# The product with V of four heads, cut into two runs of 16 matrix products on either side of a score product and a transposition

## The chip, the cores and the metric

The kernel runs on one core of a Trainium2 chip. The metric is the device time of one execution in microseconds. Five engines work side by side, each through its own list of instructions in order: TensorE (PE in the profile, its weight loads PEld), VectorE (DVE), ScalarE (ACT), GpSimd (POOL) and SyncE (SP), which issues the DMAs. They wait for one another by semaphores, which the program names.

## The reference

One layer of a transformer: differential attention with 16 heads of 32 features, and a feed-forward part with ternary weights, each followed by the residual and a layer norm. Batch 2, 1024 tokens, 512 features, all float32.

```python
attn1 = jax.nn.softmax(jnp.einsum('bhqd,bhkd->bhqk', q1, k1) / scale, axis=-1)
attn2 = jax.nn.softmax(jnp.einsum('bhqd,bhkd->bhqk', q2, k2) / scale, axis=-1)
lam = lambda_param.reshape(1, NUM_HEADS, 1, 1)
out = jnp.einsum('bhqk,bhkd->bhqd', attn1 - lam * attn2, v)
out = out.transpose(0, 2, 1, 3).reshape(B, S, D_MODEL)
...
x = _layernorm(x + out @ o_w.T)
h1 = jnp.einsum('bsd,hd->bsh', x, w1q)
h3 = jnp.einsum('bsd,hd->bsh', x, w3q)
g = jax.nn.silu(h1) * h3
x = _layernorm(x + jnp.einsum('bsh,dh->bsd', g, w2q))
```

## The kernel before, in words

The attention is cut into 256 units. A unit n is one head with 128 queries against all 1024 keys, for both softmaxes (a = 0 and 1). Four units in a row are four heads of one group with the same queries. The order of the work is written out by hand: every engine runs a loop over u = 0 ... 263, and in step u works on several units at once.

In step u TensorE does, for a = 0 and then a = 1:

1. `scores(u, a)` (line 435): two products of 512 columns into a PSUM bank pair. It waits for `exped[a]`, that is until ScalarE has read the scores of unit u - 1 out of that bank.
2. `flip(u - 3, a)` (line 448): four transpositions of 128 columns of the blended weights of unit u - 3. It waits for GpSimd's blend and for ScalarE's copy of the transposition before.
3. One half of a **side job** (`side_job`, lines 535 to 551). A side job belongs to a slot s. Its first half (part_ 0) stands at the end of step s, behind `flip(s - 3, 1)`; its second half (part_ 1) stands in the middle of step s + 1, behind `flip(s - 2, 0)`.

The side jobs are named by a table `SLOT`. Every fourth slot, s = 7, 11, 15, ... 259, is a "pv" slot: `values` (line 472), the product of the four heads' weights `mixT` with V. Its matrix products take 32 columns of the array each, one head to each quarter, and add up over 8 chunks of 128 keys into the same bank (`pv_bank`). There are 64 such slots. The other slots hold first the projections of Q, K and V (up to some 530 us), and then tiles of the output projection and of the feed-forward part ("out" line 504, "hidden" line 516, "down" line 529), which come with a period of 12 steps. Side jobs use two PSUM banks in turn; a job waits in `wait_for_bank` until the job two slots before is out of its bank (for the job behind a pv slot that is `o_lo_ok`, VectorE's line 871; ahead of a pv slot it can be `g_lo_ok`, line 913).

Around this VectorE takes the maximum of the scores (`maximum`, line 817, once for each a), ScalarE the exponentials (`exponentials`, line 643) and the copy of the transposed weights into `mixT` (`evacuate`, line 651). VectorE forms the coefficients (lines 824 to 828), GpSimd blends the two softmaxes (lines 1092, 1095). After a pv slot s, in step s + 1, ScalarE copies the transposed reciprocal sums (`take_r`, line 688) and, in some slots, two transposed pieces of y (line 695); VectorE scales the product (`scale_o`, line 867, behind `maximum(s + 1, 1)`; it waits for `pv_done` and `rT_ready`). In step s + 2 ScalarE takes its high part (line 721) and VectorE its low part (line 871). `evacuate(n, 0)` waits for `pv_done` too, since `mixT` is a ring of six; the first evacuation that needs the product of slot s stands in step s + 2. SyncE's `load_v` waits for `pv_done` at every fourth pv slot.

In what follows A is `scores(s + 1, 0)`, the scores that stand next behind the end of step s, and B is `scores(s + 1, 1)`, behind the small transpositions.

Of the kernel before, what the change touches and what calls it, by code (L numbers as in the profile page):

```python
# [14 lines left out]
H, DH = 16, 32  # L15
# [5 lines left out]
G = P // DH  # L21
# [3 lines left out]
SC = S // P  # L25
# [14 lines left out]
T_RING = 6  # L40
# [191 lines left out]
def main_block(nc, ctx, x, xT, w5, woT, lam, wff, qk, vs, oT, wq, facs, ident, ones, out, psum, proj, tern, tok, ffn):  # L232
# [13 lines left out]
    v_st = sb("v_st", [P, SC, P], F32)  # L246
    mixT = sb("mixT", [P, T_RING, SC, P], F32)
# [28 lines left out]
    pv_bank = psum[:, SIDE + 1, 0:P]  # L276
# [195 lines left out]
    def values(pe, s, qn, part_):  # L472
        if part_ == 0:
            for t in range(2):
                pe.wait_ge(evacuated[t], G * (qn + 1))
            pe.wait_ge(v_in, 16 * (qn // QT + 1))
            for c in range(SC):
                for h in range(G):
                    last = nc.tensor.matmul(pv_bank[h * DH:(h + 1) * DH, :], v_st[:, c, h * DH:(h + 1) * DH],  # L479
                                            mixT[:, (G * qn + h) % T_RING, c, :], start=c == 0, stop=c == SC - 1)  # L480
            last.then_inc(pv_done, 1)
        else:
            if s in Y_HALF:
                t, y_half = Y_HALF[s]
                pe.wait_ge(y_ok, t + 1)
                for c in range(2):
                    last = nc.tensor.transpose(y_bank[:, c * P:(c + 1) * P],
                                               ffn.y[:, t % 2, (2 * y_half + c) * P:(2 * y_half + c + 1) * P], ident[:])
                last.then_inc(y_flipped, 1)
            if s == TOTAL_SLOT:  # L490
                pe.wait_ge(summed, 3 * TERN_CHUNKS)
                nc.tensor.matmul(y_bank[:, 0:3 * TERN_CHUNKS], ones[:], part[:], start=True, stop=True).then_inc(totalled, 1)
            pe.wait_ge(rep_ready, qn + 1)
            nc.tensor.transpose(r_bank, rep[:, qn % 2].rearrange("p h d -> p (h d)"), ident[:]).then_inc(rep_flipped, 1)
# [39 lines left out]
    def side_job(pe, s, part_):  # L534
        if s not in SLOT:
            return
        kind, k, which = SLOT[s]
        if part_ == 0 and not (kind == "down" and which == 1):
            wait_for_bank(pe, s)
        if kind == "pv":  # L540
            values(pe, s, k, part_)
        elif kind == "projection":
            multiply(pe, k, side_bank(s), part_)
        elif kind == "out":
            out_projection(pe, s, k, part_)
        elif kind == "hidden":
            hidden_half(pe, s, k, which, part_)
        elif kind == "down":
            down_part(pe, s, k, which, part_)
# [923 lines left out]
```

## Time and profile before

| | |
|---|---|
| runs | 1308.07, 1302.41, 1305.18 us, median 1305.18 |
| profiled execution | 1297.8 us, its span 1296.0 us |
| granted clock, mean | 0.98 |
| PE, PEld busy | 92%, 73% of the span |
| DVE, ACT, POOL busy | 78%, 78%, 75% |

The profile is of one execution, whose span runs from its first to its last instruction. A busy share says how much of the span an engine had an instruction under way. The trace holds two records for each float32 product on TensorE that isn't a transposition, so that the 32 products of a pv slot are 64 records. In the timeline a row is a group of like instructions in a row: its start, how long it took from the first start to the last end, the engine, the line, and behind the count in brackets how long the engine had been idle before it, and what ended that. Ends of products on PE overlap with the starts of the next; the distance from start to start is what a group costs.

### The profile page before, as it was taken

The page shows a single profiled execution, that of the slowest core. Times are in us where ns is not written, and L with a number is a line of the kernel's source. Part 1 is how long each engine was busy: PE and PEld are TensorE (multiplying, and loading weights), DVE is VectorE, ACT ScalarE, POOL GpSimd, SP SyncE. Part 2 cuts the span into 40 slices and gives each one's busy share as a digit, 9 for nine tenths or more (in the row PEclk, how much of TensorE's full clock was granted, in tenths as well). Part 3 has the DMA queues.
Part 4 walks back from the last instruction along what each step waited for, and adds up shares of the span by engine and source line. Part 5 has one row for each costly group of instructions (what it writes and reads, how often), then busy time and mean ns, then how long its engine had stood idle before and what let it go on. Part 6 is the DMA issues. An engine that isn't in the chain of part 4 may idle for free.

```text
span 1296.0 us, 30573 instructions
## 1 busy us (share of the span) xinstructions
PE 1198.4 (92%) x11482; PEld 947.7 (73%) x11482; DVE 1005.3 (78%) x1857; ACT 1014.2 (78%) x2009; POOL 975.2 (75%) x649
## 2 busy tenths in 40 slices
PE   9798999899989999689999999999999999998898
PEld 8587787788767777568777777777777777776653
DVE  3488687887979988567888888888888888888543
ACT  3488687877878878578889898898898988998530
POOL 1488587767878888687888888888888888889222
PEclk9799899999999999879999999999999999999999
DMA  7678868685795966917181715253442626160300
GB/s 260 183 224 235 237 193 242 197 216 174 196 267 163 237 228 171 301 41 177 34 180 44 172 56 138 73 130 92 119 119 62 153 54 156 40 157 10 118 1 33
DMA packets 134466, 190.50 MB, mean 147 GB/s; under 512 B 14384, under 2 KB 74800, under 8 KB 133936
## 3 DMA queue, kind: packets, MB, share of 16 engines
q1 hardware_dynamic: 134320, 188.55, 53.3%
q8 instruction: 92, 1.51, 0.5%
q14 instruction: 54, 0.44, 0.1%
HBM read 133.83 MB, written 54.66 MB: 145 GB/s over the span
## 4 chain that ended last, share of the span: by engine, by line
PE 25%; DVE 11%; issue 9%; ACT 8%; DMA 3%; SPq 1%; ACTq 0%; POOL 0%; POOLq 0%; DVEq 0%
DVE nmax L817 6%; PE psum L479 5%; PE psum L435 5%; PE psum L529 4%; PE psum L448 3%; ACT mixT L651 3%; ACT e L643 3%; PE psum L587 3%; PE psum L504 2%; DMA k_st<-qk_parts 2%; PE psum L598 1%; DVE f_half_gate L903 1%; DVE psum L906 1%; ACT f_th L703 1%; DVE f_g_lo L913 1%
## 5 line engine op out<-in xcount | busy, mean ns | idle before, releaser
L817 DVE TENSOR_REDUCE nmax<-psum 128x1 f32<-128x1024 f32 x512 | 623.5, 1218 | 125.2 <-PE psum L435 123.3
L643 ACT ACTIVATE e<-psum,nmax 128x1024 f32<-128x1024 f32 x512 | 573.6, 1120 | 185.6 <-DVE nmax L817 181.3
L1095 POOL TENSOR_TENSOR e<-e 128x1024 f32<-128x1024 f32 x254 | 603.5, 2376 | 21.2
L1092 POOL TENSOR_SCALAR e<-e,coef 128x1024 f32<-128x1024 f32 x254 | 284.2, 1119 | 206.5 <-DVE coef L828 205.5
L435 PE MATMUL psum<-k_st,q_st 96*128 96x512 f32 x1024 | 369.8, 443 | 49.1 <-ACT e L643 30.7
L448 PE MATMUL psum<-ident,e 128*128 128x128 f32 x2048 | 314.4, 276 | 0.1
L448 PEld LDWEIGHTS psum<-ident,e 128*128 128x128 f32 x2048 | 249.8, 142 | 83.7 <-issue 23.2
L651 ACT ACTIVATE mixT<-psum 128x512 f32<-128x512 f32 x512 | 306.6, 599 | 2.7 <-PE psum L448 2.7
L435 PEld LDWEIGHTS psum<-k_st,q_st 96*128 96x128 f32 x1024 | 169.6, 193 | 103.6 <-ACT e L643 37.4
L479 PE MATMUL psum<-mixT,v_st 128*32 128x128 f32 x4096 | 125.6, 275 | 2.5
L479 PEld LDWEIGHTS psum<-mixT,v_st 128*32 128x32 f32 x4096 | 108.4, 110 | 15.3 <-DVE f_g_lo L913 8.1
L516 PE MATMUL psum<-f_y_hi,f_w 128*128 128x128 f16 x1056 | 103.0, 220 | 16.3 <-DVE o_lo L871 11.0
L643 ACT ACTIVATION_READ_ACCUMULATOR e<-psum,nmax 128x1 f32 x512 | 104.3, 204 | 0.0
L516 PE MATMUL psum<-f_y_lo,f_w 128*128 128x128 f16 x1056 | 102.5, 220 | 0.0
L516 PEld LDWEIGHTS psum<-f_y_hi,f_w 128*128 128x128 f16 x1056 | 71.9, 98 | 28.6 <-DVE o_lo L871 13.6
L422 PE MATMUL psum<-p_x_hi,p_w_lo 128*128 128x512 f32 x256 | 85.9, 421 | 0.0
L422 PE MATMUL psum<-p_x_hi,p_w_hi 128*128 128x512 f32 x256 | 76.9, 420 | 9.5 <-DVE o_lo L871 8.9
L422 PE MATMUL psum<-p_x_lo,p_w_hi 128*128 128x512 f32 x256 | 72.6, 406 | 0.0
L516 PEld LDWEIGHTS psum<-f_y_lo,f_w 128*128 128x128 f16 x1056 | 70.5, 98 | 0.0
L859 DVE SCALAR_TENSOR_TENSOR p_out_lo<-psum,p_out_hi 128x512 fp32r<-128x512 f32 x64 | 44.0, 687 | 27.6 <-ACT p_out_hi L681 27.5
L422 PE MATMUL psum<-p_w_raw,p_x_raw 128*128 128x128 f32 x512 | 62.3, 276 | 0.3 <-DVE o_lo L871 0.3
L422 PEld LDWEIGHTS psum<-p_w_raw,p_x_raw 128*128 128x128 f32 x512 | 59.5, 192 | 1.1 <-DVE o_lo L871 0.8
(109 smaller groups left out, 1267.3 us busy)
## 6 DMA issues: line engine op xcount, KB each, us to landing
k_st<-qk_parts SPq DMA_DIRECT2D x180, 256.0 KB, 6.1
q_st<-qk_parts SPq DMA_DIRECT2D x192, 128.0 KB, 4.2
q_raw<-in_wff SPq DMA_DIRECT2D x48, 352.0 KB, 4.1
qk_parts<-p_out_lo SPq DMA_DIRECT2D x64, 256.0 KB, 3.1
qk_parts<-p_out_hi SPq DMA_DIRECT2D x64, 256.0 KB, 3.6
p_w_raw<-in_w SPq DMA_DIRECT2D x40, 256.0 KB, 4.0
v_st<-v_rows SPq DMA_DIRECT2D x16, 512.0 KB, 4.1
w_ternary<-q_tern SPq DMA_DIRECT2D x24, 176.0 KB, 4.3
```

The source lines that it names most:

```text
L422: last = nc.tensor.matmul(dst, stationary, moving, start=start, stop=stop)
L435: last = nc.tensor.matmul(score_bank[a][:, kb, :], q_st[:, h, a, q * P:(q + 1) * P], k_st[:, h, a, kb * 512:(kb + 1) * 512], start=True, s ...
L448: last = nc.tensor.transpose(flip_bank[t][:, c * P:(c + 1) * P], e[:, n % E_RING, 0, (4 * t + c) * P:(4 * t + c + 1) * P], ident[:])
L479: last = nc.tensor.matmul(pv_bank[h * DH:(h + 1) * DH, :], v_st[:, c, h * DH:(h + 1) * DH], mixT[:, (G * qn + h) % T_RING, c, :], start=c ...
L516: last = nc.tensor.matmul(side_bank(s)[:, m * 256 + f * P:m * 256 + (f + 1) * P], ffn.w13[:, m, c, (2 * g + f) * P:(2 * g + f + 1) * P], y ...
L529: last = nc.tensor.matmul(side_bank(s), gp[:, f, :], ffn.w2[:, f, :], start=f == 0 and gp is ffn.g_hi, stop=f == FC - 1 and gp is ffn.g_lo)
L643: nc.scalar.activation(e[:, n % E_RING, a, :], score_bank[a].rearrange("p b k -> p (b k)"), ACT.Exp, bias=nmax[:, a, n % 2:n % 2 + 1], acc ...
L651: nc.scalar.activation(mixT[:, n % T_RING, 4 * t:4 * t + 4, :], flip_bank[t].rearrange("p (c q) -> p c q", q=P), ACT.Copy).then_inc(evacua ...
L817: nc.vector.tensor_reduce(nmax[:, a, n % 2:n % 2 + 1], score_bank[a], axis=AX.XY, op=ALU.max, negate=True).then_inc(maxed[a], 1)
L859: nc.vector.scalar_tensor_tensor(proj.out_lo[:, p % 2, :], bank, SCORE_SCALE if m % 2 == 0 else 1.0, proj.out_hi[:, p % 2, :].bitcast(F32) ...
L1092: nc.gpsimd.tensor_scalar(e[:, n % E_RING, 1, :], e[:, n % E_RING, 1, :], coef[:, n % SUMS:n % SUMS + 1], 1.0, ALU.mult, ALU.mult).then_in ...
L1095: nc.gpsimd.tensor_tensor(e[:, n % E_RING, 0, :], e[:, n % E_RING, 0, :], e[:, n % E_RING, 1, :], ALU.add).then_inc(blended_pool, 1)
```

## The change

The 32 products of a pv slot are cut in two. The first 16 (chunks 0 to 3 of the keys) stay at the end of step s, the last 16 (chunks 4 to 7) move to the middle of step s + 1, behind A and the transposition that follows it. The transpositions of y, the sums (in one slot) and the transposition of the reciprocal sums stand behind them, as they stood behind A's transposition before. `pv_done` is signalled behind the second 16.

```diff
             pe.wait_ge(v_in, 16 * (qn // QT + 1))
-            for c in range(SC):
-                for h in range(G):
-                    last = nc.tensor.matmul(pv_bank[h * DH:(h + 1) * DH, :], v_st[:, c, h * DH:(h + 1) * DH],
-                                            mixT[:, (G * qn + h) % T_RING, c, :], start=c == 0, stop=c == SC - 1)
+        for c in range(part_ * SC // 2, (part_ + 1) * SC // 2):
+            for h in range(G):
+                last = nc.tensor.matmul(pv_bank[h * DH:(h + 1) * DH, :], v_st[:, c, h * DH:(h + 1) * DH],
+                                        mixT[:, (G * qn + h) % T_RING, c, :], start=c == 0, stop=c == SC - 1)
+        if part_:
             last.then_inc(pv_done, 1)
-        else:
             if s in Y_HALF:
```

TensorE's order at the first pv slot (s = 7), among the projections. Line 435 is `scores`, 448 `flip`, 479 the product with V, 494 the transposition of the reciprocal sums. Before:

```order
 L435 MATMUL psum<-k_st,q_st 128x512 x2
 L448 MATMUL psum<-ident,e 128x128 x4
 L479 MATMUL psum<-mixT,v_st 32x128 x32
 L435 MATMUL psum<-k_st,q_st 128x512 x2
 L448 MATMUL psum<-ident,e 128x128 x4
 L494 MATMUL psum<-ident,rep 128x128
 L435 MATMUL psum<-k_st,q_st 128x512 x2
```

The product with V is one run of 32 ahead of A (the second row of line 435); B is the last row. The same place now:

```order
 L435 MATMUL psum<-k_st,q_st 128x512 x2
 L448 MATMUL psum<-ident,e 128x128 x4
 L479 MATMUL psum<-mixT,v_st 32x128 x16
 L435 MATMUL psum<-k_st,q_st 128x512 x2
 L448 MATMUL psum<-ident,e 128x128 x4
 L479 MATMUL psum<-mixT,v_st 32x128 x16
 L494 MATMUL psum<-ident,rep 128x128
 L435 MATMUL psum<-k_st,q_st 128x512 x2
```

A and the transposition behind it have moved ahead of 16 of the 32 products; B has the same work ahead of it as before. Nothing moves on DVE, ACT, POOL and SP.

TensorE's order at a pv slot in the feed-forward stage, with transpositions of y (line 487). Before:

```order
1982 L479 MATMUL psum<-mixT,v_st 32x128 x32
1983 L435 MATMUL psum<-k_st,q_st 128x512 x2
1984 L448 MATMUL psum<-ident,e 128x128 x4
1985 L487 MATMUL psum<-ident,f_y 128x128 x2
1986 L494 MATMUL psum<-ident,rep 128x128
1987 L435 MATMUL psum<-k_st,q_st 128x512 x2
```

The transpositions of y and of the sums stand between A's transposition and B. And now:

```order
2036 L479 MATMUL psum<-mixT,v_st 32x128 x16
2037 L435 MATMUL psum<-k_st,q_st 128x512 x2
2038 L448 MATMUL psum<-ident,e 128x128 x4
2039 L479 MATMUL psum<-mixT,v_st 32x128 x16
2040 L487 MATMUL psum<-ident,f_y 128x128 x2
2041 L494 MATMUL psum<-ident,rep 128x128
2042 L435 MATMUL psum<-k_st,q_st 128x512 x2
```

Here too only the second half of the run has moved, to a place between A's transposition and the small ones.

## Rows read from the trace of the kernel before

**Rows 1.** The page: busy time by engine, and the chain that ended last, by engine.

```profile
PE 1198.4 (92%) x11482; PEld 947.7 (73%) x11482; DVE 1005.3 (78%) x1857; ACT 1014.2 (78%) x2009; POOL 975.2 (75%) x649
PE 25%; DVE 11%; issue 9%; ACT 8%; DMA 3%; SPq 1%; ACTq 0%; POOL 0%; POOLq 0%; DVEq 0%
```

**Rows 2.** The page's costliest groups: busy us, mean ns, idle before, releaser.

```profile
L817 DVE TENSOR_REDUCE nmax<-psum 128x1 f32<-128x1024 f32 x512 | 623.5, 1218 | 125.2 <-PE psum L435 123.3
L479 PE MATMUL psum<-mixT,v_st 128*32 128x128 f32 x4096 | 125.6, 275 | 2.5
```

**Rows 3.** Windows: busy us (records) of PE, PEld, DVE, ACT, POOL, clock.

```profile
153.00:204.00 51.00, 51.00 (x469) 43.49 (x468) 41.99 (x72) 43.14 (x85) 42.65 (x27) 1.00 0.73 208
715.00:766.00 51.00, 48.64 (x555) 38.78 (x553) 43.11 (x89) 45.84 (x95) 43.63 (x31) 1.00 0.55 133
```

**Rows 4.** Timeline around the pv slot at 751 us, and PE's next idle.

```profile
751.00 1.11 ACT L643 ACTIVATE e<-psum,nmax 128x1024 f32<-128x1024 f32 x1 [0.22 <-DVE nmax L817]
751.35 1.95 PE L479 MATMUL psum<-mixT,v_st 128*32 128x128 f32 x64
...
753.54 0.43 DVE L906 SCALAR_TENSOR_TENSOR psum<-f_half_gate,psum 128x256 f32<-128x256 f32 x1
...
754.00 1.23 DVE L817 TENSOR_REDUCE nmax<-psum 128x1 f32<-128x1024 f32 x1
...
764.61 0.74 PE L435 MATMUL psum<-k_st,q_st 96*128 96x512 f32 x2 [0.28 <-ACT e L643]
```

**Rows 5.** Timeline around the pv slot at 734 us, from the transposition ahead.

```profile
733.39 0.60 PE L448 MATMUL psum<-ident,e 128*128 128x128 f32 x4
...
733.92 1.69 PEld L479 LDWEIGHTS psum<-mixT,v_st 128*32 128x32 f32 x64 [0.17 <-issue]
733.92 1.95 PE L479 MATMUL psum<-mixT,v_st 128*32 128x128 f32 x64
...
735.80 0.30 PEld L435 LDWEIGHTS psum<-k_st,q_st 96*128 96x128 f32 x2 [0.20 <-issue]
735.81 0.73 PE L435 MATMUL psum<-k_st,q_st 96*128 96x512 f32 x2
...
736.33 0.18 DVE L886 BATCH_NORM_AGGREGATE mv<-stats 128x2 f32<-128x6 f32 x1
...
736.37 0.60 PE L448 MATMUL psum<-ident,e 128*128 128x128 f32 x4
736.57 1.23 DVE L817 TENSOR_REDUCE nmax<-psum 128x1 f32<-128x1024 f32 x1
...
736.81 0.27 PE L494 MATMUL psum<-ident,rep 128*128 128x128 f32 x1
...
739.18 0.70 PE L435 MATMUL psum<-k_st,q_st 96*128 96x512 f32 x2 [0.30 <-ACT e L643]
```

**Rows 6.** Timeline at the pv slot at 717 us.

```profile
716.73 1.95 PE L479 MATMUL psum<-mixT,v_st 128*32 128x128 f32 x64
...
719.38 1.22 DVE L817 TENSOR_REDUCE nmax<-psum 128x1 f32<-128x1024 f32 x1 [0.41 <-PE psum L435]
```

**Rows 7.** Timelines behind the pv slots at 198 and 256 us.

```profile
201.07 1.23 DVE L817 TENSOR_REDUCE nmax<-psum 128x1 f32<-128x1024 f32 x1 [1.13 <-PE psum L435]
...
209.09 1.19 PE L422 MATMUL psum<-p_x_hi,p_w_hi 128*128 128x512 f32 x4 [1.83 <-DVE o_lo L871]
...
256.76 1.11 ACT L643 ACTIVATE e<-psum,nmax 128x1024 f32<-128x1024 f32 x1
...
258.02 0.73 PE L435 MATMUL psum<-k_st,q_st 96*128 96x512 f32 x2 [0.41 <-ACT e L643]
...
263.07 0.72 PE L435 MATMUL psum<-k_st,q_st 96*128 96x512 f32 x2 [0.51 <-ACT e L643]
```

**Rows 8.** VectorE's A maximum behind the pv slots at 399 and 559 us.

```profile
402.01 1.23 DVE L817 TENSOR_REDUCE nmax<-psum 128x1 f32<-128x1024 f32 x1 [0.59 <-PE psum L435]
...
562.63 1.23 DVE L817 TENSOR_REDUCE nmax<-psum 128x1 f32<-128x1024 f32 x1 [2.74 <-PE psum L435]
```

## The prediction, made before the changed kernel ran

> **What bounds the kernel now.** I read the page's busy line first: PE is busy 92% of the span, and three other engines 75 to 78% each [rows 1]. The chain that ended last is spread over PE, DVE and ACT [rows 1], so no engine bounds alone. The reader should see two things in the windows [rows 3]: among the projections PE has no idle at all in a stretch of 51 us that holds three pv slots, and in the feed-forward stage (one period of 12 steps, 51 us) it is busy 48.6, ACT 45.8, DVE 43.1. In the first stage PE's own work is the time; in the second it is PE in one part of a period, and a ring of DVE and ACT in the other.
>
> The groups then say what the product with V is [rows 2]: 4096 records, 64 slots, 125.6 us of PE, 1.95 us a slot. And the maximum, DVE's largest group, sat idle 125.2 us, 123.3 of it for line 435 [rows 2]: the scores come late for DVE, some of them because a pv run stands ahead of them. Last I read the timeline at every pv slot. In the feed-forward stage three kinds repeat:
>
> - at 717 us [rows 6] the maximum of A waits 0.41 us for PE, but PE has no idle from 716.73 until the row at 739.18, the last of [rows 5]: PE bounds;
> - at 734 us [rows 5] the maximum of A starts at 736.57 with DVE's line 886 ending at 736.51: DVE and PE are level, DVE bounds;
> - at 751 us [rows 4] line 906 ends at 753.97 and the maximum starts at 754.00: level again. PE's next idle is at 764.61.
>
> **The change, part by part.**
>
> *What it adds on PE.* The price of a switch into and out of a pv run is in [rows 5]. The run starts at 733.92 and A at 735.81: 1.89 us for 64 records. The last record takes about 0.27 us (the mean of the group, 275 ns), so it starts at 733.92 + 1.95 - 0.27 = 735.60, the pitch is 1.68/63 = 0.027, and the step out costs 0.20 where a product inside costs 0.03 (the weight load behind it shows 0.20 idle). The step in: from the start of a `flip` to the run 0.53 us (733.39 to 733.92), to the small transposition 0.44 (736.37 to 736.81): 0.09. A run of 32 records is then 31 x 0.027 + 0.20 = 1.03 us. After the change a slot has two: 2.06 - 1.89 = 0.17, plus 0.09 for the second step in: **0.26 us a slot** more on PE, B later by that, A earlier by 1.89 - 1.03 = 0.86. The step from the pv run to a small transposition is not in the trace. Its bounds are 0 beyond the pitch and the 0.20 of the step to A; I take 0.20, since it too ends a run of 32-column products with a load that uses all of the columns. So 0.09 to 0.26, taken 0.26; a gain is excluded, since no instruction goes away.
>
> The Trainium skill (TensorEngine Tiling (Array Packing), Key Properties) says that a change of tiling mode, not of tile alone, drains TensorE. It speaks against this change: four changes of mode in a slot for two. It gives no time; by it the 0.20 holds for every step out, as I took it. The skill's TensorE: Matmul & The Clock Gate (Part 2, Step-by-step: what each phase is for) has weight loads pulled ahead of running products; were that to hold across the modes the 0.20 idle in the load row would not be there, so here the trace is against it.
>
> *Who pays the 0.26.* In the feed-forward stage the kind at 717 pays in full: 12 slots, the last two of them in front of idles of PE that are long enough, so 10 x 0.26 = **+2.6 us**. The kind at 734 has the 0.30 idle at 739.18 behind it, the kind at 751 the 0.28 at 764.61: nothing. Without that cover they would cost another 22 x 0.26 = 5.7. Among the projections there are 23 slots; behind nine of them (s = 7, 11, 19, 23, 27, 35, 47, 51, 83) the timeline of PE shows no idle until the next pv slot: 9 x 0.26 = **+2.3**. The others stand in front of waits for DMAs or for line 871 and pay nothing.
>
> *What A gains.* A 0.86 us earlier helps only where DVE is free for it and where DVE or ACT, not PE, bounds what follows. At 717 DVE would be 0.41 ahead, and fall back on PE: nothing. At 734 and 751 the maximum can start with DVE's work before it: elsewhere it starts some 0.08 ahead of that work's recorded end, so at 736.43 for 736.57 and 753.89 for 754.00. Behind 751 a side job's end stands close and B's delay eats the 0.11; behind 734 ACT runs on without a gap and hands the 0.14 on: 11 x 0.14 = **-1.5**. Among the projections the wait of the next job for line 871 can shrink: behind 198 us the maximum of A waits 1.13 and PE then waits 1.83 [rows 7]; ACT has a weight split in the way, and of 0.86 about 0.5 comes through. Behind 399 us 0.59 is to be had [rows 8] and scores that PE now brings 0.26 later leave 0.3. At the other nine such waits gain and delay cancel. Behind 559 us the wait is 2.74 [rows 8], with PE and DVE both waiting in turn behind it: 0.4. Together **-1.2**.
>
> *What A can lose.* A waits for the exponential of step s. At 751 that ends at 752.11 [rows 4], and exponentials elsewhere release scores some 0.15 after their recorded end: 752.26, the first run ends at 751.35 + 1.03 = 752.38. It holds by 0.1 us. At the slot at 256 us it does not: the exponential starts at 256.76 and A can't start before 258.02 [rows 7]. The run that hid that wait now stands behind A, so B comes about 0.6 later; an idle of 0.51 at 263 us [rows 7] takes half of it: **+0.3**.
>
> *Where the edit costs nothing.* `pv_done` comes about 1.2 us later (A, its flip, the step in). Behind it wait `scale_o`, which waits for the reciprocal sums still later; the evacuation of step s + 2, on ACT with the exponentials queued behind it, a full half step away; and `load_v` on SP, with the stack loads queued behind it. V is needed three steps of 4.3 us (51/12) on, and its load lands within them. `flip(s - 2, 0)` comes 0.86 earlier; its blend is done by then in every slot that I looked at.
>
> Sum: 2.6 + 2.3 - 1.5 - 1.2 + 0.3 = **+2.5 us**. The profiled execution took 1297.8 (span 1296.0), 7.4 us below the median of the runs shown, 1305.18, within which single runs differ by 5.7; on the profile's scale 1300.3, on the median's **1307.7**.
>
> **The rivals.**
>
> 1. *No change of note*, the forecast: gains and price both small. 6.5 us (0.5%) is about what a measurement of this kernel can tell from none.
> 2. *Slower: the two added mode changes are paid at all 64 slots*, because the idles I count as cover are waits on a ring of ACT and DVE that PE feeds. From above: 64 x 0.26 = 16.6, less the 2.7 of gains, 1319. For: in the ring at 751 B, two hidden halves and the tanh follow each other closely. Against: the 0.28 and 0.30 idles. It decides when more than about 35 of the slots pay (35 x 0.26 - 2.7 = 6.4). It comes out at 1311.5 to 1319.
> 3. *Faster: A early starts the ring of DVE and ACT early, and this is carried on.* The idle of DVE ahead of the maximum of A, taken slot by slot and no more than 0.86 each, is some 20 us over the kernel; half of it coming through, with the step to the transposition hidden (0.09 at the 19 slots that pay, 1.7 us), makes -8.3, 1297. For: 123.3 us of DVE's idle are for scores [rows 2]. Against: where DVE waits longest, PE has no idle to give back [rows 3]. If all 20 came through it would be 1285; I leave that out.
> 4. *The run is cut but PE does as before*: that the hardware takes the second run at no cost and nobody uses A early gives 1305. It is within the forecast's bound and counted there.
>
> **How the numbers follow.** Forecast (rivals 1 and 4) 0.68, slower 0.18, faster 0.14. The forecast's own range is 1301 to 1311 (0.09 for 0.26 takes 3.2 off; cover that fails in half of the 22 slots adds 2.9). To leave out no more than two in ten the range reaches to 1298 and to 1315. These are the chances of the three verdicts too.
>
> **What would show it.** In the profile after: A starts about 1.03 us behind the first run, B 0.26 later against the start of the first run (at 734 the small transposition in front of B, 2.89 us behind that start now, comes at 3.15); the weight load behind the second run shows an idle of 0.2. The maximum of A at the 717 kind has lost its 0.41 of idle, and the period of 51.1 us is 51.2 to 51.3. DVE's idle for line 435 falls from 123 us to about 110. PE's idle at 764.61 and 739.18 has all but gone. Wrong would be: a period below 51.0 (rival 3), or above 51.6 (rival 2); an A that waits for its exponential behind the first run at the 751 kind, since only 0.1 us keeps it from that; a step from the second run to the transposition that costs nothing; or waits for DMAs that fall otherwise among the projections.

## The result and the profile after

The changed kernel took 1293.94 us (median of 12 runs, 1289.53 to 1298.48), the kernel before 1304.88 (12 runs, 1300.79 to 1308.07): ratio 0.9918, with an interval of 0.9902 to 0.9934. It is faster by 0.8%, 14 us below the predicted 1307.7 and below the range. The profiled execution took 1294.48, its span 1292.6. The span before was 1296.0, only 3.4 more, since that execution lay below all 12 timed runs of its kernel.

The page after, in the parts shown before [rows 1, 2]: busy time, the chain by engine, and the groups of the maximum, the exponential and the product with V.

```profile
PE 1200.8 (93%) x11482; PEld 942.3 (73%) x11482; DVE 1003.3 (78%) x1857; ACT 1015.7 (79%) x2009; POOL 974.0 (75%) x649
...
PE 43%; DVE 20%; issue 13%; ACT 10%; DMA 9%; SPq 5%; ACTq 0%; POOL 0%; POOLq 0%; DVEq 0%
...
L817 DVE TENSOR_REDUCE nmax<-psum 128x1 f32<-128x1024 f32 x512 | 623.1, 1217 | 128.5 <-PE psum L435 127.4
L643 ACT ACTIVATE e<-psum,nmax 128x1024 f32<-128x1024 f32 x512 | 572.9, 1119 | 176.1 <-DVE nmax L817 171.1
...
L479 PE MATMUL psum<-mixT,v_st 128*32 128x128 f32 x4096 | 139.2, 277 | 2.6
```

The product with V now shows 139.2 us for 125.6; a part of it is modelled ends, which now come twice a slot. VectorE's idle for line 435 has not fallen: 127.4 for 123.3. This hides the gain, since an engine that runs ahead waits longer at the next place. One engine further the gain shows. The exponentials' idle ahead of them is in these two rows of the pages, in the kernel before:

```profile
L643 ACT ACTIVATE e<-psum,nmax 128x1024 f32<-128x1024 f32 x512 | 573.6, 1120 | 185.6 <-DVE nmax L817 181.3
...
L422 PE MATMUL psum<-p_x_hi,p_w_hi 128*128 128x512 f32 x256 | 76.9, 420 | 9.5 <-DVE o_lo L871 8.9
```

and in the kernel after it is 176.1, 9.5 less, and the projections' wait for VectorE's line 871 has halved:

```profile
L422 PE MATMUL psum<-p_x_hi,p_w_hi 128*128 128x512 f32 x256 | 75.8, 416 | 5.8 <-DVE o_lo L871 4.6
```

**The price, slot by slot.** The timeline of the changed kernel at the slot that [rows 5] show before:

```profile
726.53 0.81 PEld L479 LDWEIGHTS psum<-mixT,v_st 128*32 128x32 f32 x32 [0.17 <-issue]
726.54 1.08 PE L479 MATMUL psum<-mixT,v_st 128*32 128x128 f32 x32
...
727.55 0.30 PEld L435 LDWEIGHTS psum<-k_st,q_st 96*128 96x128 f32 x2 [0.20 <-issue]
727.55 0.73 PE L435 MATMUL psum<-k_st,q_st 96*128 96x512 f32 x2
...
728.65 0.81 PEld L479 LDWEIGHTS psum<-mixT,v_st 128*32 128x32 f32 x32 [0.17 <-issue]
728.65 1.08 PE L479 MATMUL psum<-mixT,v_st 128*32 128x128 f32 x32
...
729.04 1.19 DVE L817 TENSOR_REDUCE nmax<-psum 128x1 f32<-128x1024 f32 x1
729.66 0.14 PEld L494 LDWEIGHTS psum<-ident,rep 128*128 128x128 f32 x1 [0.20 <-issue]
729.66 0.33 PE L494 MATMUL psum<-ident,rep 128*128 128x128 f32 x1
...
729.75 0.73 PE L435 MATMUL psum<-k_st,q_st 96*128 96x512 f32 x2
```

A comes 1.01 us behind the run's start (predicted 1.03), the small transposition 3.12 behind it (predicted 3.15), and the weight load behind the second run has sat idle for 0.20, as taken. By the Trainium skill (TensorEngine Tiling (Array Packing), Key Properties) each change of mode drains TensorE; the rows agree, with 0.17 into each run and 0.20 out. Against the run's start the small transposition comes 0.23 later than before (3.12 for 2.89), and B, at 729.75, 0.29 later (3.21; before it started at 736.84, 2.92 behind the run's start): a slot costs 0.29 more on TensorE (predicted 0.26).

**Where it is paid and what comes back.** Windows of the same two stages as [rows 3], and last of the stretch between the start of the slot at s = 99 and that at s = 115, first of the kernel after:

```profile
153.00:204.00 51.00, 51.00 (x464) 42.65 (x463) 42.01 (x75) 42.15 (x84) 42.86 (x26) 1.00 0.75 208
715.00:766.00 51.00, 48.96 (x554) 38.75 (x553) 43.04 (x89) 45.88 (x95) 43.72 (x31) 1.00 0.54 129
540.20:605.50 65.30, 56.30 (x647) 44.27 (x646) 53.46 (x105) 58.09 (x117) 55.93 (x37) 1.00 0.56 151
```

and that stretch before:

```profile
542.90:613.80 70.90, 62.76 (x647) 50.52 (x646) 53.60 (x105) 58.42 (x118) 56.62 (x38) 0.88 0.52 144
```

The last stretch has lost 5.6 us, with the same 647 records. Before, the granted clock in it is 0.88 of full: it stood at its lower level, 1.2 GHz, for a part; after it is 1.00.

The distances between the starts of successive pv runs, read from the timelines, tell the stages apart. "s" is the slot's number; the sum over one 12-step period of the feed-forward stage stands last.

```
s             before  again  after  six_two  held,    held
                                             s < 99
27 to 31       17.81  17.81  18.09   18.09   18.09   18.09
67 to 71       18.72  18.73  19.13   18.29   18.68   18.71
71 to 75       19.47  19.48  18.87   19.44   19.43   19.45
87 to 91       20.07  20.08  19.13   19.56   19.95   19.94
99 to 115      70.91  70.91  65.35   66.96   66.90   71.23
139 to 143     17.19  17.19  17.49   17.45   17.46   17.46
143 to 147     17.43  17.42  17.24   17.26   17.24   17.38
147 to 151     16.49  16.48  16.35   16.37   16.35   16.43
period         51.11  51.09  51.08   51.08   51.05   51.27
```

("again" is a second profile of the kernel before; the last three columns are experiments told below.) Undisturbed steps mostly repeat to 0.03 us between profiles, so that 0.1 us can be read here, while a median of runs tells some 2 us. A step at which TensorE bounds pays 0.26 to 0.30; the other two kinds of the period gain 0.19 and 0.14, and the period comes out even. Among the projections some steps gain 0.6 and 0.9, and one, from 67 to 71, loses 0.4.

### The profile page after: what moved, and what is told of

It is laid out like the page before. It is cut to its first block, busy times and chain, and to the rows that moved or that the text cites. A ratio compares the mean times of both kernels' runs of the same rounds, so it can differ in the third digit from the quotient of the medians.

```text
span 1292.6 us, 30573 instructions
## 1 busy us (share of the span) xinstructions
PE 1200.8 (93%) x11482; PEld 942.3 (73%) x11482; DVE 1003.3 (78%) x1857; ACT 1015.7 (79%) x2009; POOL 974.0 (75%) x649
## 4 chain that ended last, share of the span: by engine, by line
PE 43%; DVE 20%; issue 13%; ACT 10%; DMA 9%; SPq 5%; ACTq 0%; POOL 0%; POOLq 0%; DVEq 0%
PE psum L422 12%; DVE nmax L817 10%; PE psum L435 9%; PE psum L448 7%; DMA k_st<-qk_parts 6%; PE psum L479 5%; ACT mixT L651 4%; ACT e L643 3%; PE psum L587 3%; SPq L1214 3%; PE psum L504 3%; PE psum L529 2%; DVE f_half_gate L903 2%; DVE psum L906 2%; ACT f_th L703 2%
## 5 line engine op out<-in xcount | busy, mean ns | idle before, releaser
L817 DVE TENSOR_REDUCE nmax<-psum 128x1 f32<-128x1024 f32 x512 | 623.1, 1217 | 128.5 <-PE psum L435 127.4
L643 ACT ACTIVATE e<-psum,nmax 128x1024 f32<-128x1024 f32 x512 | 572.9, 1119 | 176.1 <-DVE nmax L817 171.1
L435 PE MATMUL psum<-k_st,q_st 96*128 96x512 f32 x1024 | 365.5, 438 | 47.7 <-ACT e L643 28.0
L479 PE MATMUL psum<-mixT,v_st 128*32 128x128 f32 x4096 | 139.2, 277 | 2.6
L479 PEld LDWEIGHTS psum<-mixT,v_st 128*32 128x32 f32 x4096 | 105.0, 110 | 26.2 <-issue 17.8
```

The costliest lines, as they stand in the source:

```text
L435: last = nc.tensor.matmul(score_bank[a][:, kb, :], q_st[:, h, a, q * P:(q + 1) * P], k_st[:, h, a, kb * 512:(kb + 1) * 512], start=True, s ...
L643: nc.scalar.activation(e[:, n % E_RING, a, :], score_bank[a].rearrange("p b k -> p (b k)"), ACT.Exp, bias=nmax[:, a, n % 2:n % 2 + 1], acc ...
L817: nc.vector.tensor_reduce(nmax[:, a, n % 2:n % 2 + 1], score_bank[a], axis=AX.XY, op=ALU.max, negate=True).then_inc(maxed[a], 1)
```

## The experiments

Each was timed in five rounds against the kernel before on the same chip. "Against" beside a result is the median of the kernel before that ran with it.

**The question.** The gain was not in the sum. My theory after the result: it is VectorE's lead. A comes 0.87 us earlier, VectorE starts its maximum earlier with it, and the time so won stays with VectorE until the next place where TensorE waits for it. A rival: the gain is in the order on TensorE alone (the second half of the product fills an idle), or in SyncE's queue, or it is the clock.

**The kernel before, again**, unchanged, to see what two like kernels differ by.

> The kernel before, unchanged, for a second profile. Clock theory (the gain of 10.9 us is mostly less time at the lower clock level, in the stage from 543 to 597 us and at the DMA waits near 130 us): a second profile again shows a granted clock of 0.83 to 0.95 between 510 and 612 us and three or more drops there, and a mean clock near 0.975. Early-A theory (the gain is scores that reach the maximum earlier, and the clock only followed by chance): the drops of the second profile lie elsewhere, and the distance from the pv slot s = 99 to s = 115 is near 66 us where the first profile had 70.9 and the changed kernel's 65.4. Time 1305 by both.

1304.88 us, ratio 1.0007 (0.9985 to 1.0028); span 1300.5. The span is 4.5 us above that of the first profile, so differences of spans below that tell nothing. The distance from s = 99 to 115 was 70.9 us at a clock of 0.88 once more, as the clock theory had it, and not near 66. In the profiles of four other kernels that are uncut there it is 67.8 to 68.2.

**The cut in one stage at a time.** `values` got a number of chunks for its first half, here for the middle; the other kernels change the line `first = ...` alone, where 8 chunks (`SC`) leave the product whole.

```diff
     def values(pe, s, qn, part_):
+        first = SC // 2 if 99 <= s <= 111 else SC
...
-        for c in range(part_ * SC // 2, (part_ + 1) * SC // 2):
+        for c in range(SC)[slice(0, first) if part_ == 0 else slice(first, SC)]:
...
+                if c == SC - 1 and h == G - 1:
+                    last.then_inc(pv_done, 1)
         if part_:
-            last.then_inc(pv_done, 1)
```

```python
first = SC // 2 if s < 99 else SC      # among the projections alone
first = SC // 2 if s > 111 else SC     # in the feed-forward stage alone
```

> The run is cut in two only at the four pv slots s = 99 to 111, ahead of the feed-forward tiles; all others as before. Clock theory: most of the gain is there, 5 to 7 us of the 10.9. Early-A theory: A moves 0.86 us earlier at four slots, 0.6 to 2.5 us in all.

> The run is cut only at the 23 pv slots among the projections (s = 7 to 95). Clock theory: 3 to 4 us of gain, from the waits for stack loads near 130 us and the drop of the clock behind them, given back at 0.2 us a slot afterwards, so 0 to -2 at s = 95. Early-A theory: -3 to -6, spread over the slots in which the maximum of A waited. The prediction's sum has +1.4 here.

> The run is cut only at the 37 pv slots from s = 115 on. The period of 12 steps is 51.05 us in the changed kernel where it was 51.11, so both theories say -0.6 us over ten periods, no more than 1; a gain above 3 us would mean that the last part behind the loop gains in most runs, which the two profiles do not show. The prediction's sum has +1.1 here.

Against 1304.11: middle 1303.19, 0.9993 (0.9974 to 1.0011). Projections 1299.28, **0.9955 (0.9937 to 0.9974)**. Feed-forward stage 1303.16, 0.9989 (0.9972 to 1.0005). Only the projections gain by themselves. The three sum to 6.7 us for 10.9 of the whole; each is uncertain by about 2.4, so whether the parts add up is not decided.

**The lead taken away**, with the instructions of TensorE left as the change has them: A's maximum waits for the first four products of the second run.

```diff
                                         mixT[:, (G * qn + h) % T_RING, c, :], start=c == 0, stop=c == SC - 1)
+                if c == SC // 2 and h == G - 1:
+                    last.then_inc(hold, 1)
...
     def maximum(dve, n, a):
+        if a == 0 and n - 1 in SLOT and SLOT[n - 1][0] == "pv":
+            dve.wait_ge(hold, SLOT[n - 1][1] + 1)
         dve.wait_ge(scored[a], n + 1)
```

> The changed kernel's order on TensorE, but behind each pv slot VectorE's maximum of A waits in addition until the first four products of the second run are done, 2.6 us behind the start of the first run, which is when the kernel before let it start (2.65). So PE pays for the added changes of mode, and VectorE gets nothing early. Lead theory (the gain is VectorE's lead behind A, which also lets SyncE, whose queue waits for VectorE's lines 924, 859 and 871, issue the stack loads earlier): the gain is lost and the price of the modes stays, 1305 to 1311. Clock theory (the second run fills PE where it would idle, so that its clock falls less often): most of the gain stays, 1294 to 1298, and the mean clock is near 0.983.

1306.18 us against 1303.60, 1.0016 (0.9998 to 1.0034): the whole gain is gone. What is left, 2.6 us, would be the price, and its interval just holds no change too. The mean granted clock of these runs is 0.980, for 0.978 of the kernel before beside them and 0.983 of the changed one, so a part of the clock's rise has gone with the gain. In the timeline the maximum starts 2.60 us behind the run's start (738.02), where it was 2.65 before [rows 5] and 2.50 after:

```profile
738.02 1.08 PE L480 MATMUL psum<-mixT,v_st 128*32 128x128 f32 x32
...
739.03 0.73 PE L436 MATMUL psum<-k_st,q_st 96*128 96x512 f32 x2
...
740.13 1.08 PE L480 MATMUL psum<-mixT,v_st 128*32 128x128 f32 x32
...
740.62 1.22 DVE L822 TENSOR_REDUCE nmax<-psum 128x1 f32<-128x1024 f32 x1
```

The page of this kernel has the exponentials' idle back, at 190.0 us (176.1 after), and part of the projections' wait for line 871 (here 876), at 6.8 (4.6 after, 8.9 before):

```profile
L646 ACT ACTIVATE e<-psum,nmax 128x1024 f32<-128x1024 f32 x512 | 573.3, 1120 | 190.0 <-DVE nmax L822 185.6
...
L423 PE MATMUL psum<-p_x_hi,p_w_hi 128*128 128x512 f32 x256 | 75.4, 414 | 7.4 <-DVE o_lo L876 6.8
```

So it is not TensorE's order in itself.

**The same hold among the projections only** (the condition has `and n - 1 < 99` added).

> The changed kernel with VectorE's lead held back as in e5_held, but only behind the 23 pv slots among the projections (s below 99); from s = 99 on it is the changed kernel. Lead theory (what the cut gains among the projections, 4 to 5 us in the profiles, is VectorE's lead, at the waits for stacks and for line 871): that gain goes and the price of the modes stays, so 5 to 7 us above the changed kernel, 1299 to 1301, and s = 7 to 99 takes 467 to 470 where it took 463 to 464. Rival (there the gain is only that PE is busier ahead of its waits, whoever has the lead): 1294 to 1296.

1300.71 against 1304.84, 0.9965 (0.9949 to 0.9980): 6.8 of the 12.2 us by which the held kernel differs from the changed one are made among the projections (by the ratios to the kernel before, 6.1 of 12.8; each of these is uncertain by some 3). Of the rest, 4.3 stand in the distance from s = 99 to 115 of the two profiles, but a part of that is the clock, 0.97 in the one and 0.93 in the other. From s = 7 to 99 the profile took 470.1 us, as expected, and that of the first held kernel 467.1, for 463.1 in the changed one. The mean granted clock is 0.981 here, for 0.975 beside it, nearly the rise of the changed kernel, with only 4.1 us of gain: what is lost among the projections is not the clock's. The table shows the two held kernels losing the gains at 71 to 75 and 87 to 91, while the 0.28 at 27 to 31 stays.

**All 32 products behind A** (`first = 0`): a longer lead still, and no added change of mode.

> All 32 products of a pv slot stand in one run behind A and its transposition, none ahead of A. No mode change is added to the kernel before, and A can start 1.9 us earlier than before, 1.0 earlier than in the changed kernel, if its exponential is done. Lead theory: as fast as the changed kernel or faster among the projections (A's exponential is mostly done there), so 1290 to 1295 in all, but in the feed-forward stage A now waits up to 0.9 us for its exponential with nothing to do, up to 20 us in all if none of it is covered: between 1290 and 1305, with s = 95 reached earlier than in the changed kernel and a period above 51.1. Clock theory: more idle of PE in front of A, lower clock, slower than the changed kernel in every stage.

1323.65, **1.0158 (1.0133 to 1.0183)**, slower by 20 us and far above the 1290 to 1305 that I expected. Among the projections, too, the longer lead brought nothing more: 465.3 us from s = 7 to 99, for 463.1 in the changed kernel. A now comes before ScalarE has read the bank. From its timeline in the feed-forward stage, A waiting 1.10 us for its exponential, and the run of 64 records behind it:

```profile
720.38 1.11 ACT L645 ACTIVATE e<-psum,nmax 128x1024 f32<-128x1024 f32 x1 [0.22 <-DVE nmax L819]
...
721.73 0.71 PE L435 MATMUL psum<-k_st,q_st 96*128 96x512 f32 x2 [1.10 <-ACT e L645]
...
722.81 1.96 PE L480 MATMUL psum<-mixT,v_st 128*32 128x128 f32 x64
```

The view of its waits (us in total, times, the longest) has 72.6 us of them:

```profile
PE psum L435 <- ACT e L645: 72.6, 89, 7.0
```

The same view of the kernel after has 28.0:

```profile
PE psum L435 <- ACT e L643: 28.0, 41, 7.1
```

The first 16 products are what fills TensorE while ScalarE works.

**24 products ahead of A and 8 behind** (`first = 6`): half of the lead, same changes of mode.

> Every pv slot is cut after 24 of the 32 products in place of 16: the same number of mode changes and the same price, but A only 0.44 us earlier than before in place of 0.87. Lead theory: where the lead of the changed kernel was used in full among the projections it is halved, the feed-forward stage keeps its small gains (0.11 to 0.19, less than the lead), so about 1297 to 1301, between the changed kernel and the one with the lead held back (1306). Clock theory (what counts is that PE's work is spread): 1294.

1297.01, 0.9929 (0.9906 to 0.9953). At 87 to 91 it gains half of what the even cut gains (19.56 for 20.07 and 19.13); in the feed-forward period it gains as much. In total it can't be told from the even cut.

**SyncE's queue.** In the profiles the loads of raw weights, which wait for VectorE's partial sums of them (line 924, at the end of a step), came earlier behind the pv slots, and with them the stack loads queued behind. If that is the gain, the sums moved between the two maxima should bring it to the kernel before, and add little to the changed one.

```diff
                 if a == 0:
+                    for k in range(3 * TERN_CHUNKS):
+                        if u == sum_at(k):
+                            sum_chunk(dve, k)
                     between_halves(dve, u)
...
-            for k in range(3 * TERN_CHUNKS):
-                if u == sum_at(k):
-                    sum_chunk(dve, k)
```

> The kernel before (no cut), but in the steps 5 to 28 VectorE takes the sums of weight chunks (line 924) between its two maxima of a step in place of at the end of the step. SyncE's queue, which waits for each sum before it loads the next chunk, and holds the stack loads behind that, is let go some 2 us earlier in those steps. Lead theory through SyncE: the waits for stacks between 118 and 140 us shrink and the kernel gains 1.5 to 4 us, with 15 to 19 taking 24.5 to 26 us for 26.1 to 28.1. If the queue doesn't matter: 1304 to 1306, since the maxima of a = 1 only come 0.9 us later under PE's cover.

> The changed kernel with the same move of the sums. If the cut's gain at the stack loads goes through SyncE's queue, both gains overlap and this is no more than 2 us below the changed kernel (1292 to 1294); if they are of different origin they add up (1289 to 1291). If the queue doesn't matter, 1294.

Before with this move 1303.38, 0.9995 (0.9977 to 1.0013); changed kernel with it 1294.48, 0.9936 (0.9915 to 0.9957). Neither moved. So the gain does not come through the sums. The queue waits for lines 859 and 871 as well, and no run moved those alone; but TensorE's waits for stack loads from s = 7 to 99, for which the queue would matter, are no shorter in the changed kernel: 14.6 us, for 12.7 to 16.3 in the six profiles that are uncut there.

**The kind that only pays left uncut**, and the rest cut:

```python
first = SC if s > 111 and s % 12 == 7 else SC // 2
```

> The changed kernel, but in the feed-forward stage the first pv slot of each period of 12 steps (s = 115, 127, 139, ...; the kind at 717 us) keeps its 32 products in one run; all others are cut. In the profiles this step of the period got longer by the cut (17.19 to 17.48 us) while the two others got shorter (17.43 to 17.24, 16.49 to 16.35). Price theory (a cut costs 0.26 to 0.29 where PE bounds and gives what VectorE's lead gives elsewhere, slot by slot): the first returns to 17.2, the other two stay, the period falls from 51.05 to 50.75, 11 periods make -3, so about 1291. Rival (the shorter steps need the lead of the step before): all three return to those of before, 51.1, and the time is the changed kernel's, 1294.

1293.33 (6 runs), 0.9911 (0.9889 to 0.9932). The period is 50.82 us, the lowest of any kernel, from the starts of two uncut runs a period apart, at 714.48 and 765.30.

Of the 11 times 0.26 us that this saves, 2.0 stand in the distance from s = 115 to 251 (575.3 for 577.3); in the time of the whole, 0.6 us is inside the uncertainty.

**A filler for the clock.** The kernel before, with useless products of 128 columns between the projections' end and the feed-forward stage, where the granted clock falls. They write a bank that nobody reads; the output is as before.

```diff
                     flip(pe, u - LAG, a)
+                if 101 <= u <= 106 and u - 1 + a not in SLOT:
+                    if u == 101 and a == 0:
+                        pe.wait_ge(step[0], 1)
+                    for k in range(2):
+                        nc.tensor.matmul(psum[:, SIDE, 0:P], ones[:], ones[:], start=True, stop=True)
```

> The kernel before, with two products of 128 columns without a use (ones by ones, into a bank that nobody reads meanwhile) behind each transposition of the steps 101 to 106 that has no side job behind it, 9 pairs in all, where PE otherwise waits for exponentials. They add some 0.2 us of PE work each time and give nobody a lead. Share of the clock: if the drops at 550 to 590 us in the kernel before come from those idles, some of them go, the distance from s = 99 to 115 falls from an average of 69 us toward 67.8, and the median by 1 to 2 us; the cut's own part there (one drop in each: 50.5 for 51.5 from s = 99 to 111) then stands at 1 us. If clock and idle have nothing to do with each other there: 69 and 1304, or up to 1 us more for the added products.

1302.82, 0.9984 (0.9965 to 1.0003), with the mean granted clock at 0.9805 where the kernel before, run beside it, has 0.9757. Work that is of no use costs nothing there and may give something back, but the interval holds no change. Its profile took 67.8 us from s = 99 to 115 at 0.97, which three uncut kernels without a filler show as well.

## Why the prediction was wrong

**What bounds the kernel: right.** TensorE has no idle in 153 to 204 us after as before, and its steps there grew by 0.28 each.

**What it adds on PE: right.** 0.29 a slot for 0.26, and the step to the small transposition, which no row of before showed, is the 0.20 that I took.

**Who pays: right in the main, and less than I had summed.** The kind at 717 pays 0.26 to 0.30 in its undisturbed slots (predicted 10 x 0.26 = 2.6; e.g. 17.19 to 17.49), and 0.18 in the last, s = 235. Of the nine slots that I named among the projections, four pay 0.26 to 0.30 (s = 11, 19, 23, 27), 51 pays 0.36, and 35, 83 and 47 pay 0.18, 0.09 and 0.02, together 1.8 us for 2.1; the step behind s = 7 differs by 1 us between profiles of one kernel. The held kernel is the price without most of the gains: +2.6 us (-0.3 to +4.4 by its interval), for 5.2 with the +0.3 of the slot at 256. That +0.3 could not be read: in the profile after, the granted clock was at its lower level when this slot began.

**Gain in the feed-forward stage: too small, and of little weight.** The kind at 734 gained 0.19 for 0.14. That at 751 gained 0.14 for nothing, since B's delay did not eat it. Together 11 x 0.33 = 3.6 for 1.5, which makes the period even. The 0.1 us by which A was to clear its exponential at 751 held.

**"What A gains", among the projections: the step that failed.** I wrote that of 0.86 us some is to be had at three slots (-1.2), and that "at the other nine such waits gain and delay cancel". I had looked at each slot for whether VectorE is free and what TensorE next waits for close behind, and took VectorE's lead as lost wherever TensorE had no idle. It is carried on. TensorE's waits for line 871 from s = 7 to 99 (us in total, times, the longest), before and after:

```profile
PE psum L422 <- DVE o_lo L871: 9.3, 11, 1.8
...
PE psum L422 <- DVE o_lo L871: 5.0, 10, 0.8
```

They are 9.3 to 10.2 us in all six profiles of kernels uncut there, 5.0 to 5.1 in the four with the even cut, 5.6 with 24 and 8, and 8.0 and 8.1 in the two held kernels. At these eleven waits I had counted a gain of 0.5 and of 0.3, and nothing at the other nine. The slot s = 87, before:

```profile
477.92 1.95 PE L479 MATMUL psum<-mixT,v_st 128*32 128x128 f32 x64
...
478.73 1.22 DVE L817 TENSOR_REDUCE nmax<-psum 128x1 f32<-128x1024 f32 x1
...
479.86 0.69 DVE L859 SCALAR_TENSOR_TENSOR p_out_lo<-psum,p_out_hi 128x512 fp32r<-128x512 f32 x1
...
480.57 1.23 DVE L817 TENSOR_REDUCE nmax<-psum 128x1 f32<-128x1024 f32 x1
...
488.59 1.21 PE L422 MATMUL psum<-p_x_hi,p_w_hi 128*128 128x512 f32 x4 [1.56 <-DVE o_lo L871]
```

and after:

```profile
475.80 1.21 DVE L817 TENSOR_REDUCE nmax<-psum 128x1 f32<-128x1024 f32 x1
...
475.95 1.08 PE L479 MATMUL psum<-mixT,v_st 128*32 128x128 f32 x32
...
476.93 0.68 DVE L859 SCALAR_TENSOR_TENSOR p_out_lo<-psum,p_out_hi 128x512 fp32r<-128x512 f32 x1
...
477.73 1.23 DVE L817 TENSOR_REDUCE nmax<-psum 128x1 f32<-128x1024 f32 x1
...
485.68 1.20 PE L422 MATMUL psum<-p_x_hi,p_w_hi 128*128 128x512 f32 x4 [0.78 <-DVE o_lo L871]
```

Before, the maximum in front of A's starts 0.81 us behind the pv run's start and line 859, which splits a projection, 1.94 behind; after, the one starts 0.15 ahead of the run and the other 0.98 behind. A's own maximum is 1.78 behind where it was 2.65. So VectorE comes to this slot already 0.96 ahead of where it stood, with a lead from the slot before, s = 83. Two steps on, TensorE waits for line 871, 1.56 us before and 0.78 after, and here the lead is paid out: 87 to 91 is 0.94 shorter, where I had put nothing. With the lead held back (among the projections only) the same rows are again as before:

```profile
484.28 1.08 PE L480 MATMUL psum<-mixT,v_st 128*32 128x128 f32 x32
...
484.96 1.21 DVE L822 TENSOR_REDUCE nmax<-psum 128x1 f32<-128x1024 f32 x1
...
486.09 0.68 DVE L864 SCALAR_TENSOR_TENSOR p_out_lo<-psum,p_out_hi 128x512 fp32r<-128x512 f32 x1
...
486.88 1.22 DVE L822 TENSOR_REDUCE nmax<-psum 128x1 f32<-128x1024 f32 x1
...
494.83 1.21 PE L423 MATMUL psum<-p_x_hi,p_w_hi 128*128 128x512 f32 x4 [1.59 <-DVE o_lo L876]
```

The maximum starts 0.68 behind the run, line 864 (859 before) 1.81 behind, and the wait is 1.59.

What carries the lead from one slot to the next is not VectorE alone. At the first maximum of step 86 VectorE is only 0.09 us earlier against the run at s = 83 (459.92 before, 457.86 after) than it was, since TensorE brings these scores no earlier. GpSimd, behind VectorE's line 828, has kept the whole of it: its line 1095 starts 0.89 earlier. VectorE's line 944, a comparison for the ternary weights, runs meanwhile. Before:

```profile
471.06 2.39 POOL L1095 TENSOR_TENSOR e<-e 128x1024 f32<-128x1024 f32 x1
...
472.00 1.83 DVE L944 TENSOR_SCALAR q_below<-q_raw,half 128x704 f16<-128x704 f32 x1
```

and after:

```profile
468.11 2.39 POOL L1095 TENSOR_TENSOR e<-e 128x1024 f32<-128x1024 f32 x1
...
469.86 1.03 DVE L944 TENSOR_SCALAR q_below<-q_raw,half 128x704 f16<-128x704 f32 x1
```

Line 944 ends 0.38 behind the end of GpSimd's instruction before and 0.39 after, so it takes 1.83 us in the one and 1.03 in the other, and VectorE has its lead back. Why the two engines are tied in this way no run here shows. In the kernel held among the projections it takes 1.84.

The same coupling can cost. From 67 to 71 the changed kernel loses 0.41: VectorE's line 951 now starts 0.09 before GpSimd's line 1095 ends, and ends 0.75 behind the next instruction of GpSimd, line 1086, where before it ended 0.75 behind line 1095; it comes out 0.39 later. The step from 71 to 75 gives 0.60, so that the two together give 0.19, and both held kernels are back at the values of before in both.

In undisturbed steps these gains and the price come out near zero from s = 7 to 99. What the profiles show beyond that lies in steps that differ between executions of one kernel, where TensorE waits for stack loads or the clock falls. From s = 7 to 99 six profiles of kernels uncut there took 464.8 to 471.3 us, mean 468.2, and five cut there 463.1 to 466.5, mean 464.3: 3.9 us. From s = 99 to 115 it is a mean of 69.0 uncut (six) and 66.4 cut (six), the clock included. From 115 to 251 it is nothing, 577.3 for 577.3. That is 6.5 of the 10.9 us; the other 4 I can't place in single profiles, whose last stretch alone, from s = 251 on, takes 104.6 to 109.8 us over the kernels.

**Rival 3 is what happened**, at 1297 for a measured 1293.9. Its bound from below, 1285 if all of VectorE's idle were won back (1287 with its own price of 1.7), and its 1297 enclosed the result; I had given it 0.14. That its number came so near is in part luck: it took the step to the transposition as hidden, and that step costs its 0.20 in full. With the price that was measured, half of the 20 us would have made it 1300 (an estimate: 1305.2 + 19 x 0.26 - 10). What I held against it, that TensorE has no idle to give back where VectorE waits longest, is true of those steps, but the lead does not end with them.

**The clock, and what stays open.** The stretch from s = 99 to 115 can be read at like clock. Windows of it in the kernel cut only in the middle, and in the one cut only in the feed-forward stage:

```profile
549.00:615.90 66.90, 57.80 (x649) 45.35 (x648) 53.55 (x105) 58.39 (x118) 56.39 (x37) 0.97 0.55 151
```

```profile
547.70:615.80 68.10, 57.19 (x647) 45.82 (x646) 53.82 (x105) 58.10 (x117) 55.95 (x37) 0.97 0.53 145
```

At 0.97 it takes 66.9 cut (66.9 in the kernel held among the projections too) and 67.8 to 68.2 uncut: the cut itself gives 1.0. After, at 1.00, it takes 65.3; before, at 0.88, 70.9. So the 5.6 us between those two are 1.0 for the cut, 1.6 for the clock's step from 0.97 to 1.00, and 3.0 for that from 0.88 to 0.97. Whether the cut made the clock fall less often was not settled. Over all runs the mean granted clock is 0.976 before and 0.983 after, and lines through the five sets of runs of the kernel before (12 to 35 each) have 5 to 10 us go with 0.01 of it, 6.8 for all together, by which 4 to 5 of the 10.9 us go along with the clock. The Trainium skill (TensorE: Matmul & The Clock Gate, Part 1) has the clock follow TensorE's activity, by which this would be a consequence of the change; the filler run speaks for it weakly, and its interval includes no effect. Whether the three stages cut one at a time add up to the whole is open too.

What of the prediction's signs came true: the 0.2 of idle behind the second run, A and the small transposition to 0.03 us, the 0.30 idle of TensorE behind the kind at 734, which is gone, and the 0.41 of idle at the kind at 717, which is gone:

```profile
709.05 1.08 PE L479 MATMUL psum<-mixT,v_st 128*32 128x128 f32 x32
...
711.00 0.29 DVE L906 SCALAR_TENSOR_TENSOR psum<-f_half_gate,psum 128x128 f32<-128x128 f32 x1
...
711.17 1.08 PE L479 MATMUL psum<-mixT,v_st 128*32 128x128 f32 x32
711.21 1.22 DVE L817 TENSOR_REDUCE nmax<-psum 128x1 f32<-128x1024 f32 x1
```

The maximum at 711.21 follows line 906 at once. Not true: a period of 51.2 to 51.3 (it was 51.08), VectorE's idle at 110 (127), and the 0.28 idle of TensorE behind the kind at 751 gone (it is still there, at 756.90).

## What to carry to other kernels

When an edit brings one engine's input forward, don't stop at the next place where another engine bounds: follow that engine's lead over several steps, also through an engine that waits for it and whose instructions in turn hold up its own, until somebody waits for it, and count it there. The price of an edit on the bounding engine can be read to 0.03 us from a few rows, its gain can't; to size it, build the kernel with the price and without the lead (one added wait). And a total of idle time before an operation can rise while that engine runs earlier; look one engine further down, at who waits for it.

## What the runs showed of the hardware

- A change of mode on TensorE costs the same whatever follows: 0.20 us from a run of 32-column products to 96-row scores, to a transposition of y and to the one of the sums, and 0.17 of idle on the load queue into the run. A second run in a slot costs 0.26 to 0.30 where TensorE bounds.
- VectorE's line 944 (128x704) takes 0.57 to 0.58 us while GpSimd rests. Where it meets GpSimd's line 1095 and nothing else of GpSimd, it ends 0.38 to 0.40 behind the end of that instruction (all but one of 141 such cases in the profiles of all the kernels), and takes up to 2.25 us. Line 951 takes 0.94 to 0.95 alone, and with line 1095 mostly ends 0.75 to 0.78 behind it. Line 924, a sum over as many elements, takes 0.87 to 0.89 with GpSimd at work or not.
- In the runs of the kernel before, 0.01 of mean granted clock goes with 5 to 10 us in 1,300. Which of the two moves the other is not shown.
- Undisturbed steps of the same code mostly agree to 0.03 us between profiles, while the whole spans of the kernel before differ by 4.5 us, and its last stretch, from s = 251 to the end, took 104.9 in one profile and 106.7 in the other (109.8 in the changed kernel).
